# Expert weight parts made once and kept, and a router with its weight stationary

## What was changed

The high and low parts of all 12 units' weights get a place of their own (`UE_hi`, `UE_lo`, `US_hi`, `US_lo`; the low parts lie in place of the loaded weights) and are made once: two units in each of steps 29, 30 and 31 of the latent attention, and the others between the layer norms behind them. ScalarE and GpSimd make none in the batches. The load of the weights has a semaphore of its own (`ld_u`).
The router's weight is padded to 32 columns and becomes the stationary side, each batch in a column group of its own, so the logits come out turned; VectorE copies them out of PSUM, and two transposes bring them back. The router moves behind `expert_up(0, 2)`, and `expert_down(0, 0)` goes between it and its transposes.

```diff
-        "e_gate": tiles(g["L1_ffn_w_gate"]),
+        "e_gate": tiles(np.pad(g["L1_ffn_w_gate"], ((0, 0), (0, 32 - E6)))),
...
+        with ExitStack() as at_end:
+            UE_lo = passing(at_end, "UE_lo", [P, KT, E6, 2, I6], F32R)
+            US_lo = passing(at_end, "US_lo", [P, KT, 2, SH6], F32R)
         big = sb("big", [P, 16384])
+        with ExitStack() as at_end:
+            UE_hi = passing(at_end, "UE_hi", [P, KT, E6, 2, I6], F32R)
         work = sb("work", [P, 9216])
...
+        with ExitStack() as last:
+            E_lo = passing(last, "E_lo", [P, KT, T], F32R)
...
-        e_gate = sb("e_gate", [P, KT, E6])
+        e_gate = sb("e_gate", [P, KT, 32])
+        e_lT = sb("e_lT", [P, S])
...
-        EL = bank[6][:, 0:NT * E6].rearrange("p (t e) -> p t e", t=NT)
+        ER = bank[6][:, 0:S]
+        EL = bank[4][:, 0:S].rearrange("p (t g e) -> p g t e", t=TB, g=B)[:, :, :, 0:E6]
 
 
...
-            E_hi, E_lo = passing(last, "E_hi", [P, KT, T], F32R), passing(last, "E_lo", [P, KT, T], F32R)
-            U_hi = passing(last, "U_hi", [P, 2, KT, 2, I6], F32R)
-            passing(last, "l_u_place", [P, 2, 2, 512])
-            U_lo = passing(last, "U_lo", [P, 2, KT, 2, I6], F32R)
+            E_hi = passing(last, "E_hi", [P, KT, T], F32R)
+            passing(last, "Gw_end", [P, 1024])
+            US_hi = passing(last, "US_hi", [P, KT, 2, SH6], F32R)
...
+        def unit_part(u, of_experts, of_shared):
+
+            if u < E6:
+                return of_experts[:, :, u]
+            return of_shared[:, :, :, (u - E6) * P:(u - E6) * P + P]
...
             sp.wait_ge(al_ok, KT * 6)
-            sp.dma_start(e_gu, a["e_gu"]).then_inc(ld_6, 16)
+            sp.dma_start(e_gu, a["e_gu"]).then_inc(ld_u, 16)
             sp.wait_ge(al_ok, KT * HP2)
-            sp.dma_start(e_sgu, a["e_sgu"]).then_inc(ld_6, 16)
+            sp.dma_start(e_sgu, a["e_sgu"]).then_inc(ld_u, 16)
             sp.wait_ge(lb_rot, TILES * CHUNKS)
...
+            def layer_norm_lo(b):
+
+                pool.wait_ge(e_hi, b + 1)
+                cols = slice(b * S, b * S + S)
+                nc.gpsimd.tensor_tensor(E_lo[:, :, cols], HT[:, :, cols], E_hi[:, :, cols].bitcast(F32), ALU.subtract).then_inc(e_lo, 1)
+
+            def unit_lo(u):
+
+                pool.wait_ge(u_hi, u + 1)
+                for k in range(KT):
+                    ins = nc.gpsimd.tensor_tensor(unit_part(u, UE_lo, US_lo)[:, k], unit_weights(u)[:, k],
+                                                  unit_part(u, UE_hi, US_hi)[:, k].bitcast(F32), ALU.subtract)
+                ins.then_inc(u_lo, 1)
...
                 if s % 4 == 0 and 2 <= s // 4 + 2 < HP2:
                     for k in range(KT):
                         fused_lo(s // 4 + 2, k)
-
-            def layer_norm_lo(b):
-
-                pool.wait_ge(e_hi, b + 1)
-                cols = slice(b * S, b * S + S)
-                nc.gpsimd.tensor_tensor(E_lo[:, :, cols], HT[:, :, cols], E_hi[:, :, cols].bitcast(F32), ALU.subtract).then_inc(e_lo, 1)
-
-            def unit_lo(b, u):
-
-                pool.wait_ge(u_hi, UNITS * b + u + 1)
-                for k in range(KT):
-                    ins = nc.gpsimd.tensor_tensor(U_lo[:, u % 2, k], unit_weights(u)[:, k], U_hi[:, u % 2, k].bitcast(F32),
-                                                  ALU.subtract)
-                ins.then_inc(u_lo, 1)
-
-            for b in range(B):
-                if b:
-                    ln_power(5, b)
-                    layer_norm_lo(b - 1)
-                if b == 2:
-                    unit_lo(0, 0)
-                    unit_lo(0, 1)
+                if s >= STEPS - 3:
+                    unit_lo(2 * (s - STEPS + 3))
+                    unit_lo(2 * (s - STEPS + 3) + 1)
+
+            for b in range(1, B):
+                ln_power(5, b)
+                layer_norm_lo(b - 1)
+                unit_lo(2 * b + 4)
+                unit_lo(2 * b + 5)
             layer_norm_lo(B - 1)
-            for u in range(2, UNITS):
-                unit_lo(0, u)
-            with nc.gpsimd.Fori(1, B) as b:
-                for u in range(UNITS):
-                    unit_lo(b, u)
 
         @block.vector
         def _(v):
...
-                v.wait_ge(er_mm, 1)
-                link(nc.vector.tensor_reduce(mx, EL, AX_X, ALU.max))
-                nc.vector.tensor_tensor(lg, EL, mx.unsqueeze(2).broadcast_to(wide), ALU.subtract).then_inc(er_sub, 1)
+                by_batch = [P, B, TB, E6]
+                v.wait_ge(er_tr, 1)
+                link(nc.vector.tensor_reduce(mx.rearrange("p (b t) -> p b t", b=B), EL, AX_X, ALU.max))
+                nc.vector.tensor_tensor(lg.rearrange("p (b t) e -> p b t e", b=B), EL,
+                                        mx.rearrange("p (b t) -> p b t", b=B).unsqueeze(3).broadcast_to(by_batch),
+                                        ALU.subtract).then_inc(er_sub, 1)
                 v.wait_ge(er_exp, 1)
                 link(nc.vector.tensor_reduce(sm, ex, AX_X, ALU.add))
...
                         gated_lo(0, 0)
                         gated_unit(b, 1)
                         gated_lo(1, 1)
+                        v.wait_ge(er_mm, 1)
+                        nc.vector.tensor_copy(e_lT[:, :], ER).then_inc(er_lT, 1)
                         route()
                     if 2 <= u < E6 + 2:
                         add_expert(b, u - 2, after or u > 2)
...
+            def unit_hi(u):
+
+                if u == 0:
+                    act.wait_ge(lu_mm, CHUNKS)
+                    act.wait_ge(ld_u, 32)
+                nc.scalar.copy(unit_part(u, UE_hi, US_hi), unit_weights(u)).then_inc(u_hi, 1)
...
                             fused_hi(p, k)
                 if STEPS - 1 <= s <= STEPS:
                     layer_norm_hi(s - STEPS + 1)
-
-            def unit_hi(b, u):
-
-                act.wait_ge(eg_mm, UNITS * b + u - 1)
-                nc.scalar.copy(U_hi[:, u % 2], unit_weights(u)).then_inc(u_hi, 1)
+                if s >= STEPS - 3:
+                    unit_hi(2 * (s - STEPS + 3))
+                    unit_hi(2 * (s - STEPS + 3) + 1)
 
             def down_weights_hi(n):
...
-                nc.scalar.copy(U_hi[:, u], unit_weights(u)).then_inc(u_hi, 1)
+            unit_hi(10)
+            unit_hi(11)
             for b in range(2, B):
                 if b == B - 1:
+                    act.wait_ge(ld_6, 16 * 2)
                     act.wait_ge(lf_mm, NT)
                     for n in range(UNITS // 4):
                         down_weights_hi(n)
                 layer_norm_hi(b)
 
 
-            def moe_tanh(b, first, more):
+            def moe_tanh(b, first):
 
                 for u in range(UNITS):
-                    if u + 1 < UNITS and u + 1 >= first:
-                        unit_hi(b, u + 1)
-                    if u + 1 == UNITS and more:
-                        unit_hi(b + 1, 0)
...
-            moe_tanh(0, 2, True)
-            with nc.scalar.Fori(1, B - 1) as b:
-                moe_tanh(b, 1, True)
-            moe_tanh(B - 1, 1, False)
+            moe_tanh(0, 2)
+            with nc.scalar.Fori(1, B) as b:
+                moe_tanh(b, 1)
             gated_hi(UNITS * B - 1, UNITS - 1, True)
 
         @block.tensor
...
                 U = UNITS * b + u
                 if after or u >= 2:
                     pe.wait_ge(eg_ok, U - 1)
-                pe.wait_ge(u_lo, U + 1)
+                if not after:
+                    pe.wait_ge(u_lo, u + 1)
                 if u == 0:
                     pe.wait_ge(e_lo, b + 1)
                 for gu in range(2):
                     for k in range(KT):
-                        for m, (w_part, x_part) in enumerate(((U_hi, E_hi), (U_hi, E_lo), (U_lo, E_hi))):
-                            ins = mm(EG[u % 2][:, gu, :], w_part[:, u % 2, k, gu, :], x_part[:, k, ds(b * S, S)],
+                        w_hi, w_lo = unit_part(u, UE_hi, US_hi), unit_part(u, UE_lo, US_lo)
+                        for m, (w_part, x_part) in enumerate(((w_hi, E_hi), (w_hi, E_lo), (w_lo, E_hi))):
+                            ins = mm(EG[u % 2][:, gu, :], w_part[:, k, gu, :], x_part[:, k, ds(b * S, S)],
                                      start=(k == 0 and m == 0), stop=(k == KT - 1 and m == 2))
                 ins.then_inc(eg_mm, 1)
...
+            pe.wait_ge(lf_read, NT)
+            expert_up(0, 2, False)
             pe.wait_ge(ln_ht, 6 * B)
-            pe.wait_ge(lf_read, NT)
-            for t in range(NT):
-                for k in range(KT):
-                    ins = mm(EL[:, t, :], HT[:, k, t * P:t * P + P], e_gate[:, k, :], start=(k == 0), stop=(k == KT - 1))
+            for k in range(KT):
+                for b in range(B):
+                    ins = mm(ER[32 * b:32 * b + 32, :], e_gate[:, k, :], HT[:, k, b * S:b * S + S], start=(k == 0), stop=(k == KT - 1))
             ins.then_inc(er_mm, 1)
-            moe(0, False, 2)
+            expert_down(0, 0, False)
+            pe.wait_ge(er_lT, 1)
```

(21 more changed lines are left out.)

## The program it belongs to

```python
x = x + _L1_xattn_ref(_layernorm(x), ctx_512, ...)      # the latent attention, 16 heads
x = x + _L1_ffn_ref(_layernorm(x), ...)

def _L1_ffn_ref(hidden_states, w_gate, w_gate_up, w_down, w_sh_gate_up, w_sh_down):
    x = hidden_states.reshape(-1, 256)                   # 1024 tokens
    router_logits = x @ w_gate                           # 8 experts
    probs = softmax(router_logits)
    topk_w, topk_ids = top_k(probs, 2)
    topk_w = topk_w / sum(topk_w)
    combine = sum(topk_w[..., None] * one_hot(topk_ids, 8), axis=1)
    gu = einsum('th,ehf->etf', x, w_gate_up)             # 256 -> 2 x 128 per expert
    act = silu_and_mul(gu)
    eo = einsum('eti,eih->eth', act, w_down)
    routed = einsum('te,eth->th', combine, eo)
    shared = silu_and_mul(x @ w_sh_gate_up) @ w_sh_down  # 256 -> 2 x 512 -> 256
    return routed + shared
```

## Where the time went without the edit

| | before |
|---|---|
| time, median of 3 | 1022.34 us (1021.75 to 1023.64) |
| the profiled execution: time, span | 1021.72 us, 1019.8 us |
| PE busy | 939.1 us (92%) |
| DVE busy | 630.4 us (62%) |
| ACT busy | 516.9 us (51%) |
| POOL busy | 406.5 us (40%) |
| mean granted clock of TensorE | 0.961 |

### One profiled run, no edit

The page is one execution under the profiler, slowest core; times in us unless marked ns, Lnnn a source line. Parts: engine busy times, 40 slices in busy tenths (PEclk is TensorE's granted clock), DMA queues, the critical chain, the costliest instruction groups (busy, mean ns, idle before and its releaser), DMA issues.

```text
span 1019.8 us, 17485 instructions
## 1 busy us (share of the span) xinstructions
PE 939.1 (92%) x5716; PEld 748.3 (73%) x5716; DVE 630.4 (62%) x1723; ACT 516.9 (51%) x1746; POOL 406.5 (40%) x353
## 2 busy tenths in 40 slices
PE   5899999999998997998889999789999999889998
PEld 3777878878887885666766666567777777679998
DVE  7566666676665215243345767666666664389997
ACT  3556555665555001223248778246666665336664
POOL 4242232322422001000045558556666664156664
PEclk9899999999999998579899999999999999979999
DMA  5201110111102302400000000000020101000000
GB/s 147 102 29 50 36 49 28 36 49 34 36 23 53 141 1 65 168 31 1 0 1 2 2 1 2 1 0 2 1 83 1 42 4 40 1 1 2 11 10 21
DMA packets 12153, 33.24 MB, mean 33 GB/s; under 512 B 2680, under 2 KB 7800, under 8 KB 11136
## 3 DMA queue, kind: packets, MB, share of 16 engines
q1 hardware_dynamic: 12096, 32.50, 9.4%
HBM read 31.45 MB, written 1.05 MB: 32 GB/s over the span
## 4 chain that ended last, share of the span: by engine, by line
PE 72%; DVE 15%; ACT 6%; POOL 3%; issue 3%; DVEq 0%; DMA 0%; ACTq 0%; POOLq 0%
PE bank L1686 11%; PE bank L2141 6%; PE bank L2047 6%; PE bank L1803 5%; PE bank L2082 4%; PE bank L2203 3%; PE bank L2117 3%; PE bank L2106 3%; PE bank L2095 3%; PE bank L1697 3%; PE bank L1721 3%; PE bank L1709 3%; PE bank L2127 2%; PE bank L1928 2%; POOL work L706 2%
## 5 line engine op out<-in xcount | busy, mean ns | idle before, releaser
L668 POOL TENSOR_TENSOR norm<-norm,half 128x16 f32<-128x16 f32 x16 | 46.4, 2903 | 214.5 <-DVE norm L859 214.5
L903 DVE TENSOR_TENSOR work<-bank,work 128x256 f32<-128x256 f32 x128 | 54.0, 422 | 95.3 <-ACT work L1357 87.0
L1686 PE MATMUL bank<-W_hi,H_hi 128*128 128x512 f32 x256 | 111.6, 436 | 0.8 <-POOL H_lo L656 0.8
L1686 PE MATMUL bank<-W_hi,H_lo 128*128 128x512 f32 x256 | 102.3, 399 | 0.0
L1686 PE MATMUL bank<-W_lo,H_hi 128*128 128x512 f32 x256 | 101.6, 397 | 0.0
L640 POOL TENSOR_TENSOR ln_r<-ln_var,half 128x2 f32<-128x2 f32 x24 | 16.8, 699 | 202.6 <-DVE ln_var L809 202.4
L1357 ACT ACTIVATE work<-bank 128x128 f32<-128x128 f32 x128 | 35.4, 277 | 116.9 <-PE bank L1686 116.8
L744 POOL TENSOR_TENSOR work<-work,l_rc 128x512 f32<-128x512 f32 x64 | 65.4, 1044 | 67.2 <-DVE l_rc L1146 67.2
L774 POOL TENSOR_TENSOR U_lo<-big,U_hi 128x256 fp32r<-128x256 f32 x96 | 70.3, 754 | 38.6 <-ACT U_hi L1599 38.6
L1554 ACT ACTIVATE work<-bank,l_nm 128x256 f32<-128x256 f32 x128 | 59.0, 473 | 49.6 <-DVE l_nm L1140 49.2
L1335 ACT ACTIVATE sq_out<-work 128x128 f32<-128x128 f32 x256 | 76.0, 301 | 9.2 <-DVE work L904 9.2
(11 more groups left out here) (237 smaller groups left out, 2671.9 us busy)
## 6 DMA issues: line engine op xcount, KB each, us to landing
HN<-in_w_head SPq DMA_DIRECT2D x15, 512.0 KB, 3.2
work<-in_qkv_b SPq DMA_DIRECT2D x16, 192.0 KB, 3.1
o_w<-in_o_w SPq DMA_DIRECT2D x1, 2048.0 KB, 7.9
o_w<-in_wo_T SPq DMA_DIRECT2D x1, 2048.0 KB, 12.7
big<-in_wq SPq DMA_DIRECT2D x1, 2048.0 KB, 18.6
big<-in_e_gu SPq DMA_DIRECT2D x1, 2048.0 KB, 8.8
work<-in_wkc SPq DMA_DIRECT2D x1, 1536.0 KB, 8.3
X<-in_x SPq DMA_DIRECT2D x4, 256.0 KB, 4.2
```

The source lines that it names most:

```text
L903: nc.vector.tensor_tensor(qk_tok[:, t % 4, :], PJ[t % 3][:, 0:2 * D0], qkv_b[:, j, 0:2 * D0], ALU.add)
L1686: ins = mm(PJ[t % 3][:, :], x_part[:, k, cols], w_part[:, j, k, :], start=(k == 0 and m == 0), stop=(k == KT - 1 and m == 2))
```

## Measured

Slower: a run takes 0.67% more time than it did.

The changed kernel takes 1029.57 us, median of 4 executions (1028.83 to 1030.84), against 1022.96 us for the kernel before in the same comparison (1021.75 to 1023.64). The ratio is 1.0067, 95% interval 1.005 to 1.0085: slower by about 6.6 us, above the predicted range (1018.5 to 1028.0 us).

The account below looks back on a forecast made before the run. Up to the routing a chain of handovers bounds the kernel, behind it TensorE's nearly gapless work. Terms 3.4 + 1.7 + 1 - 1.5 - 2.5 = +2.1 us on 1022.3, a little taken off: 1024.0 us, range 1018.5 to 1028.0.

Parts of the forecast that it names:

- The two costs of GpSimd's place: GpSimd's subtractions in step 31 and beside the last layer norm: chain later by about 3.4 us and 1.7 us.
- the step that failed: Batches behind the choice of experts: no waits for a cast and subtraction, VectorE not slowed by GpSimd, -2.5 us.
- the low parts ahead of the power: Step 31: GpSimd takes units 4 and 5 before the second layer norm's power, moving the chain by about 3.4 us.
- GpSimd beside the last layer norm: Units 10 and 11 on GpSimd there: normalising 1.51 us against 0.73, with small operations around it +1.7 us.
- the choice of experts: Behind the router: the choice begins 0 to 2.5 us later against its inputs, taken as +1 us.
- The choice was to run 1.5 us faster: VectorE's choice of experts: no GpSimd subtraction runs beside it, so about -1.5 us.
- the units behind the choice of experts: Units in the batches: no wait for a cast and subtraction (1.44 us), VectorE not slowed by GpSimd, -2.5 us.
- the 0.4 us that the forecast then took off for the clock: Around 878 us: a longer idle of TensorE may swallow its slow stretch; a little taken off the sum.
- the strongest way to a faster kernel: Clock back soon after the pause at 901: choice some 2 us earlier, GpSimd's slowing worth 4 us, time 1018.5 us.

## Afterwards

### Why the prediction was wrong

**The main cause.** The kept weight parts save 36 casts and subtractions, but TensorE waited for those only about 0.6 us in all, while of the 12 that are left two were put on the chain of waits ahead of a layer norm's power, and two more beside the last layer norm. In the profile the changed kernel needs 6.0 us more from step 31 of the latent attention to the end (154.24 against 148.23). The place of GpSimd's subtractions in the order made 5.0 of them, 3.33 by making the layer norm's power wait for the low parts of two units (and for ScalarE's cast ahead of them), and 1.70 by subtracting beside the last layer norm on VectorE. TensorE's clock made 1.9, falling in a wait of 4.6 us that the new router opens. The choice of experts began 0.5 us later and was 1.4 us shorter. With all low parts moved to where GpSimd has slack, the ratio to the kernel before went from 1.0067 to 1.0019, and with the old router as well to 0.9977. Between the two kernels with the old router that move alone took this part from 152.25 to 146.68 us. The two costs of GpSimd's place were forecast; the step that failed is the one behind the choice of experts.

**Right: the low parts ahead of the power.** The forecast said that GpSimd takes two units ahead of the power in step 31, and that the chain moves by 3.4 us. It moved by 3.33 (5.09 to 8.42 us), with ScalarE's cast of 0.53 us and four pieces of 2.77 us together on the chain. What it did not see is that the place has no free side: with the power put first and nothing else, GpSimd's subtractions ran beside VectorE instead (the layer norm's own low part among them) and stretched its normalising to 2.06 us, and the whole was nearly as long as without that move (154.0 against 154.2 us).

**Right: GpSimd beside the last layer norm.** 1.7 us were forecast from the normalising's 1.51 against 0.73 us, and 1.70 were measured; with the low parts of units 8 to 11 moved away, the two small operations and the normalising took 0.17, 0.17 and 0.75 us, and 1.45 us came back at that place. The Trainium skill, "SBUF — State Buffer", section "Who interferes with whom", says that a VectorE instruction with two inputs in SBUF contends with a GpSimd instruction that reads SBUF, and that one in a two-port mode contends with GpSimd for the pair of ports they share, which whoever issues first holds for its whole instruction. The trace agrees on the contention: a VectorE operation on two columns with two inputs in SBUF took 0.65 us instead of 0.16 beside GpSimd's pieces of 0.7 us.

**Right in sum: the choice of experts.** It was to begin 0 to 2.5 us later against the last normalising, taken as +1; it was +0.45 (8.42 to 8.87 us). The shorter router gained nothing for it, because the router stood behind unit 2, and unit 2 waited until VectorE had gated unit 0: TensorE idled for 2.57 us there and then worked unit 2 in 2.90 us at the low clock. The choice was to run 1.5 us faster for want of a subtraction beside it; it was 1.41 (8.14 to 6.73 us up to unit 4).

**Wrong: the units behind the choice of experts, forecast at -2.5 us, measured at +1.9.** The forecast took 2.5 us off there, because the units would no longer wait for a cast and a subtraction of 1.44 us and GpSimd would no longer slow VectorE in the batches. This term missed by 4.4 us. The forecast's terms add up to +2.1 us and the measured ones to +6.0, so the others together missed by 0.5 us the other way; the 0.4 us that the forecast then took off for the clock missed too. The term has two errors. First, the forecast charged the old kernel with waits that it hardly had. The subtraction of 1.44 us ran beside unit 4's own matmuls, and TensorE waited for it once, for about 0.6 us: units 4 and 5 took 5.20 us (918.49 to 923.69), and 4.59 us with all parts in GpSimd's slack and the old router, where nothing stood between them. Behind that the units of the kernel before followed each other every 2.14 us. VectorE, which was busy for 46.2 of 50 us from 950 to 1000 us, fell to 41.2 of 50 and GpSimd from 33.8 to 0, and TensorE did not gain: it held 421 matmuls in those 50 us before and 419 after. It had been the limit all along. These are two stretches of the kernel before, around unit 4's start and in the batches (stretch, length, busy time of PE, PEld, DVE, ACT and POOL, PEclk, DMA):

```profile
915.00:920.00 5.00, 2.75 (x23) 2.54 (x22) 4.62 (x16) 1.20 (x3) 0.76 (x2) 1.00 0.00 0
...
950.00:1000.00 50.00, 50.00 (x421) 49.93 (x420) 46.22 (x106) 30.42 (x70) 33.76 (x48) 1.00 0.03 11
```

And these are TensorE's two waits there, ahead of unit 4 and of unit 5:

```profile
918.49 0.39 PE L2141 MATMUL bank<-E_hi,U_hi 128*128 128x256 f32 x1 [2.25 <-DVE work L1250]
...
921.32 0.36 PE L2141 MATMUL bank<-E_hi,U_hi 128*128 128x256 f32 x1 [0.43 <-POOL U_lo L774]
```

Second, it never asked what TensorE does while VectorE chooses. In the old order the router ran at half clock (32 matmuls in 6.95 us), and units 2 and 3 came behind it, beside the choice; TensorE's wait before unit 4 was 2.25 us and the clock was at 1.00 ahead of it and behind it. The new router is done in 1.00 us and stands behind unit 2, so only unit 3's matmuls and one output product are left for the time of the choice. TensorE waits 4.63 us, the clock falls, and units 4 and 5 start at 0.51: unit 4's first 12 matmuls take 2.93 us. With 36 matmuls that nobody reads put into the wait they take 1.70 us, and the stretch from unit 4 to the end went from 103.25 to 101.18 us; with the old router put back and the kept parts left in, they take 1.70 us too and the stretch went to 101.20. Both agree with the kernel before (101.31). The Trainium skill, "TensorE: Matmul & The Clock Gate", section "HAM oscillation — how this bites in real kernels", describes a wait inside a kernel (there for a DMA) that puts the clock back to its low level, so that the work behind it starts slow. The traces here agree: behind the wait of 4.63 us the clock was at 0.51, and with the matmuls put into the wait it stayed at 1.00.

**Where the clock was weighed, it was at the wrong place.** The forecast took a little off because a longer idle of TensorE at 878 us might swallow the slow stretch there. The eight products behind that idle took 1.91 us in both kernels, so nothing was swallowed. Nor did the clock come back early behind the pauses at the last layer norm, which the forecast gave as the strongest way to a faster kernel: unit 2 still ran at 0.50.

**Not part of the change.** Of the 7.7 us between the two profiled spans, 1.7 are there already at the start of step 31's maxima. They arise between 439 and 454 us, in untouched code at another clock. The medians (6.6 us apart, interval 5.1 to 8.7 us by the ratio) fit the 6.0 us from there to the end.

### What to carry to other kernels

Work that is taken off a busy but unbinding engine is worth what the binding engine waits for it, and here that was about 0.6 us; read it from the binding engine's instruction count in a fixed stretch, not from the other engine's busy share. When work is made once and early, put it where its engine has measured slack and where no short operation of a chain runs beside it on an engine that it slows. The same 12 units' subtractions cost 5.0 us in one place and nothing in another: there the stretch from step 31's maxima to the end of the last normalising took 30.3 us, as in the kernel before (30.4).

Before a slow piece of TensorE work is shortened, look at what it hides: a piece that keeps TensorE occupied up to the next dependency can be cheaper than a wait of 4.6 us with a clock that has to come back.

### What the runs showed of the hardware

- TensorE was busy for all 7.0 us of the old router (32 matmuls of 8 columns), and the granted clock over it was 0.51 in the kernel before and 0.50 in the kernel with the old router and all parts in GpSimd's slack, the lower of its two levels (1.2 GHz). In the kernel before it came back at about 913.7 us, during the first output product behind unit 2; in the changed kernel at about 915.3, as the new router began.
- A router with 32 stationary columns in four column groups takes 1.00 us for 8 x 256 columns of fp32 at a granted clock of 1.00, 1.87 us at 0.50 (with units 6 to 11 made early), and 1.62 us at a mean of 0.62 (with the power put first).
- The batches are a little slower with the kept parts: a unit's 18 matmuls take 2.16 us instead of 2.14 and a batch 25.92 instead of 25.77 us, in every run with kept parts, whatever the router. That is about 0.5 us in all and eats most of the 0.6 us of the saved wait. The cause stays open.
- Profiles of nearly the same program differ by up to 3.9 us at the start of step 31's maxima (870.68 to 874.60). In the two profiles that were compared further ahead, the difference went with a slow stretch of the clock in an earlier stage (0.50 and 0.70 from 440 to 450 us). Gains of 1 to 3 us could be told from segments between common events, and not from the spans.
